# One projection for keys and values, and values made token-major by transposes, in an attention and feed-forward kernel

## What was changed

The weight is used as it is, 64 key columns and 64 value columns, so six matmuls of 256 columns give keys in rows 0-63 and values in rows 64-127. ScalarE copies this result to a tile kvT, subtracting the null value from the value rows, and signals that the bank is free. It then rounds the key rows twice, into the upper and lower half of the key tile, and VectorE makes the low part in two instructions. After the six transposes of pair 1 (in step 2 of the batch) TensorE transposes the two halves of kvT into a spare part of the same two banks, and ScalarE and VectorE each copy one half of the values from there behind their copy of the probabilities. The transposes of pair 2 wait for those copies.

```diff
-        wkv_h, wkv_l = sb("wkv_h", [P, KD, 3 * DH], F32R), sb("wkv_l", [P, KD, 3 * DH], F32R)
-        wk_h, wk_l, wv_h, wv_l = (wkv_h[:, :, 0:P], wkv_l[:, :, 0:P], wkv_h[:, :, P:], wkv_l[:, :, P:])
+        wkv_h, wkv_l = sb("wkv_h", [P, KD, 2 * DH], F32R), sb("wkv_l", [P, KD, 2 * DH], F32R)
...
-        v_next = sb("v_next", [P, TT, DH])
+        kvT = sb("kvT", [P, N])
+        kv_bias = sb("kv_bias", [P, 1])
...
-                    sp.dma_start(wkv_raw[:, :, DH:], wkv_rows).then_inc(wkv_in, 16)
-                    sp.dma_start(wkv_raw[:, :, 0:DH], wkv_rows[:, :, 0:DH]).then_inc(wkv_in, 16)
+                    sp.dma_start(wkv_raw[:, :, :], wkv_rows).then_inc(wkv_in, 16)
...
                 elif kind == "KV":
+                    if first:
+                        act.wait_ge(kv_zero, 1)
+                        act.wait_ge(kv_biased, 1)
+                    else:
+                        act.wait_ge(trans_done, PAIRS * (c - 1) + 2)
+                        act.wait_ge(k_ready, c)
+                    a.activation(kvT[:, :], G_ps[bank][:, 0:N], ACT.Identity,
+                                 bias=kv_bias[:, :]).then_inc(kvT_done, 1)
+                    act.wait_ge(kvT_done, c + 1)
                     if not first:
                         act.wait_ge(scores_done, H * c)
-                    a.activation(k_h[:, 1:C1], G_ps[bank][:, 0:N], ACT.Copy).then_inc(k_hi, 1)
+                    for r in (0, DH):
+                        i = a.activation(k_h[r:r + DH, 1:C1], kvT[0:DH, :], ACT.Copy)
+                    i.then_inc(k_hi, 1)
...
                 a.activation(pT[:, 2 * (p % 4), :], T_ps[0][:, 0:N + P], ACT.Copy).then_inc(pT_even, 1)
+                if p == 1:
+                    if not (isinstance(b, int) and b == 0):
+                        act.wait_ge(pv_done, COUPLES * b)
+                    a.activation(v_live[:, 0, :], T_ps[0][:, N + P + DH:N + 2 * P], ACT.Copy).then_inc(v_ready, 1)
...
                 elif kind == "KV":
                     dve.wait_ge(k_hi, c + 1)
-                    v.tensor_tensor(k_l[:, 1:C1], bank[:, 0:N], view(k_h[:, 1:C1]), ALU.subtract
-                                    ).then_inc(k_ready, 1)
-                    if not first:
-                        dve.wait_ge(v_ready, c)
-                    for t in range(TT):
-                        i = v.tensor_tensor(v_next[:, t, :], bank[:, N + t * DH:N + (t + 1) * DH],
-                                            nv_row[:, :], ALU.subtract)
-                    i.then_inc(kv_ready, 1)
+                    for r in (0, DH):
+                        i = v.tensor_tensor(k_l[r:r + DH, 1:C1], kvT[0:DH, :], view(k_h[0:DH, 1:C1]), ALU.subtract)
+                    i.then_inc(k_ready, 1)
...
+                if p == 1:
+                    if not (isinstance(b, int) and b == 0):
+                        dve.wait_ge(pv_done, COUPLES * b)
+                    v.tensor_copy(v_live[:, 1, :], T_ps[1][:, N + P + DH:N + 2 * P]).then_inc(v_ready, 1)
...
-            def take_values(b):
-                if not (isinstance(b, int) and b == 0):
-                    dve.wait_ge(pv_done, COUPLES * b)
-                dve.wait_ge(kv_ready, b + 1)
-                v.tensor_copy(v_live[:, :, :], v_next[:, :, :]).then_inc(v_ready, 1)
...
                     for kd in range(KD):
-                        three(bank[:, 0:N], wk_h[:, kd, :], wk_l[:, kd, :], xT_h[:, kd, :], xT_l[:, kd, :],
-                              kd == 0, kd == KD - 1)
-                    for t in range(TT):
-                        rows = slice(t * P, (t + 1) * P)
-                        for kd in range(KD):
-                            last = three(bank[:, N + t * DH:N + (t + 1) * DH], xT_h[:, kd, rows],
-                                         xT_l[:, kd, rows], wv_h[:, kd, :], wv_l[:, kd, :],
-                                         kd == 0, kd == KD - 1)
+                        last = three(bank[:, 0:N], wkv_h[:, kd, :], wkv_l[:, kd, :], xT_h[:, kd, :],
+                                     xT_l[:, kd, :], kd == 0, kd == KD - 1)
...
+                if p == 2:
+                    pe.wait_ge(v_ready, TT * (b + 1))
                 pe.wait_ge(even_done, n + 1)
...
+                    if p == 1:
+                        pe.wait_ge(kvT_done, b + 1)
+                        last = nc.tensor.transpose(T_ps[i][:, N + P:N + 2 * P], kvT[:, i * P:(i + 1) * P],
+                                                   ident[:, :])
```

More of the change, by code:

```diff
@@ L189, in build @@
         out_sb = sb("out_sb", [P, TT, DIM])
[L190 to L193, removed]
+        row_sb = sb("row_sb", [P, 2 * DIM])
+        gout_row, b2_row = row_sb[:, 0:DIM], row_sb[:, DIM:2 * DIM]
+        wkv_raw = sb("wkv_raw", [P, KD, 2 * DH])
         col_sb = sb("col_sb", [P, 3 * KD + FM + 2])
@@ L225, in build @@
         wkv_hi, wkv_done = sem("wkv_hi"), sem("wkv_done")
+        kv_zero, kv_biased, kvT_done = sem("kv_zero"), sem("kv_biased"), sem("kvT_done")
         chunk_deq, chunk_hi = sem("chunk_deq"), sem("chunk_hi")
@@ L243, in build @@
         q_hi, k_hi, nk_hi = sem("q_hi"), sem("k_hi"), sem("nk_hi")
-        q_ready, kv_ready, xT_split, hT_split = (
-            sem("q_ready"), sem("kv_ready"), sem("xT_split"), sem("hT_split"))
+        q_ready, xT_split, hT_split = sem("q_ready"), sem("xT_split"), sem("hT_split")
         a_normed, u_ready, out_ready = sem("a_normed"), sem("u_ready"), sem("out_ready")
         emptied = {"F2": out_ready, "W": a_normed, "X": xT_split, "Q": q_ready, "HT": hT_split,
-                   "F1": u_ready, "KV": kv_ready, "BT": b1_done}
+                   "F1": u_ready, "KV": kvT_done, "BT": b1_done}
         x_stats, x_aggr, x_vare, x_rstd, xn_ready = (
@@ L545, in batch @@
                     g.memset(maskrow[:, 0:CS:C0], 0.0).then_inc(mask_edge, 1)
+                    g.memset(kv_bias[0:DH, :], 0.0).then_inc(kv_zero, 1)
                     g.memset(ident[:, :], 0.0).then_inc(ident_zero, 1)
@@ L721, in batch @@
                     act.dma_start(bias[:, lo:hi, :], bias_rows[:, lo:hi, :]).then_inc(bias_in[0], 16)
-                    act.dma_start(row_sb[:, :], rows.broadcast_to([P, 2 * DIM + DH])).then_inc(rows_in, 16)
+                    act.dma_start(row_sb[:, :], rows.broadcast_to([P, 2 * DIM])).then_inc(rows_in, 16)
                     act.wait_ge(cols_in, 16)
                     a.activation(k_h[:, 0:C1 + 1:C1], nk_col.broadcast_to([P, 2]), ACT.Copy).then_inc(nk_hi, 1)
-                    act.wait_ge(wkv_in, 32)
+                    a.activation(kv_bias[DH:P, :], nv_col[DH:P, :], ACT.Copy, scale=-1.0).then_inc(kv_biased, 1)
+                    act.wait_ge(wkv_in, 16)
                     for kd in range(KD):
@@ L1037, in batch @@
                         x_norm(b)
-                    if p == 2 and attends(b):
-                        take_values(b)
                     if inside(b, 1, B):
@@ L1242, in values @@
                 if q % COUPLES == 0:
-                    pe.wait_ge(v_ready, b + 1)
+                    pe.wait_ge(v_ready, TT * (b + 1))
                 pe.wait_ge(pT_even, 2 * n + 2)
@@ L1338 @@
                                    col(np.tile(null_v, 2))], axis=1),
-        "rows": np.concatenate([v["cond_g_out"], v["ffn_fc2_bias"], null_v])[None, :],
+        "rows": np.concatenate([v["cond_g_out"], v["ffn_fc2_bias"]])[None, :],
     }
```

## The computation

```python
xn = layernorm(x, g_in)                       # (8, 256, 256)
q  = (xn @ Wq) * DH ** -0.5                   # 16 heads of DH = 64
kv = xn @ Wkv                                 # Wkv: (256, 128)
k, v = kv[..., :64], kv[..., 64:]             # one head of each
k = concat([null_k, k]); v = concat([null_v, v])
attn = softmax(where(mask & causal, q @ k.T + bias, -big))
out = layernorm((attn @ v) @ Wo, g_out)
h = layernorm(out) * gamma + beta
result = x + out + 0.5 * (silu(h @ W1 + b1) @ W2 + b2)
```

## Baseline

| | before |
|---|---|
| time of the profiled execution | 433.66 us (span 431.9 us) |
| PE busy | 392.9 us (91%) |
| POOL busy | 333.4 us (77%) |
| DVE busy | 305.2 us (71%) |
| ACT busy | 287.2 us (66%) |
| PE in the chain that ended last | 58% |
| POOL in that chain | 16% |
| DVE in that chain | 12% |

### One profiled run, no edit

One profiled execution on the slowest core, in us unless ns is written; L12 is line 12 of the kernel. 1 busy time (PEld: TensorE's weight loads), 2 busy tenths in 40 slices (PEclk: granted clock), 3 DMA queues, 4 the chain that ended last, 5 costly groups with the idle time before them and its releaser, 6 DMA issues.

```text
span 431.9 us, 11215 instructions
## 1 busy us (share of the span) xinstructions
PE 392.9 (91%) x3500; PEld 351.0 (81%) x3500; DVE 305.2 (71%) x1052; ACT 287.2 (66%) x873; POOL 333.4 (77%) x401
## 2 busy tenths in 40 slices
PE   5686987979999999999899999999999999798995
PEld 5675876959789987989799987998798979677985
DVE  2578996666876788577876788487866786556554
ACT  3385797667784878477875878478856795467122
POOL 4269737688996899769987899779976999578243
PEclk9578998989999999999999999999999999969999
DMA  6482331000000100010100110010000010000000
GB/s 209 172 307 99 105 117 29 25 2 2 27 3 11 41 27 0 0 49 0 27 0 12 36 27 0 0 49 27 0 0 24 0 27 2 26 0 26 2 25 26
DMA packets 13036, 16.86 MB, mean 39 GB/s; under 512 B 2384, under 2 KB 11344, under 8 KB 12880
## 3 DMA queue, kind: packets, MB, share of 16 engines
q1 hardware_dynamic: 12432, 15.78, 11.2%
q10 hardware_dynamic: 576, 0.73, 0.5%
HBM read 14.41 MB, written 2.10 MB: 38 GB/s over the span
## 4 chain that ended last, share of the span: by engine, by line
PE 58%; POOL 16%; DVE 12%; issue 9%; ACT 2%; DMA 2%; DVEq 0%; POOLq 0%; SPq 0%; ACTq 0%
PE G_ps L1120 12%; PE G_ps L1122 10%; PE G_ps L1121 10%; PE O_ps L1251 8%; PE S_ps L1217 8%; PE T_ps L1232 7%; POOL score L528 5%; POOL score L489 4%; POOL y_l L519 3%; DVE score L943 2%; DMA scratch<-in_wq 2%; DVE pT L967 2%; POOL x_rs L493 1%; DVE o_l L973 1%; DVE x_st L916 1%
## 5 line engine op out<-in xcount | busy, mean ns | idle before, releaser
L657 ACT ACTIVATE score<-score,neg_max 128x129 f32<-128x129 f32 (+1 forms) x256 | 113.4, 446 | 18.1 <-DVE neg_max L943 17.1
L489 POOL TENSOR_TENSOR score<-maskrow,bias 128x386 f32<-128x386 f32 x128 | 120.6, 963 | 3.6 <-PE T_ps L1232 1.9
L528 POOL TENSOR_SCALAR score<-score,rdenom 128x128 f32<-128x128 f32 x112 | 91.6, 828 | 22.1 <-DVE rdenom L951 21.6
L943 DVE CUSTOM_DVE_ANT_0 score<-S_ps,score 128x129 f32<-128x129 f32 (+1 forms) x256 | 76.3, 353 | 39.8 <-PE S_ps L1217 21.0
L666 ACT ACTIVATE score<-score,rdenom 128x128 f32<-128x128 f32 (+1 forms) x128 | 51.1, 448 | 35.1 <-DVE rdenom L951 35.1
L1232 PE MATMUL T_ps<-ident,score 128*128 128x128 f32 x384 | 55.3, 282 | 17.6 <-POOL score L528 13.2
L1232 PEld LDWEIGHTS T_ps<-ident,score 128*128 128x128 f32 x384 | 43.8, 144 | 22.5 <-issue 21.4
L1251 PE MATMUL O_ps<-pT,v_live 128*64 128x256 f32 (+1 forms) x512 | 52.0, 348 | 0.0
L657 ACT ACTIVATION_READ_ACCUMULATOR score<-score,neg_max 128x1 f32 x256 | 48.2, 188 | 0.0
L1217 PE MATMUL S_ps<-k_h,q_h 64*128 64x130 f32 (+1 forms) x256 | 43.4, 335 | 5.2 <-DVE neg_max L943 3.0
L1251 PEld LDWEIGHTS O_ps<-pT,v_live 128*64 128x64 f32 x512 | 33.5, 144 | 16.2 <-issue 6.5
(11 more groups left out here) (113 smaller groups left out, 1147.0 us busy)
## 6 DMA issues: line engine op xcount, KB each, us to landing
xs<-in_x SPq DMA_DIRECT2D x8, 256.0 KB, 3.0
scratch<-in_q SPq DMA_DIRECT2D x4, 512.0 KB, 3.5
scratch<-in_s SPq DMA_DIRECT2D x4, 512.0 KB, 4.8
scratch<-in_x SPq DMA_DIRECT2D x8, 256.0 KB, 2.7
out_rows<-out_sb SPq DMA_DIRECT2D x16, 128.0 KB, 1.7
bias<-in_bias_rows SPq DMA_DIRECT2D x1, 1544.0 KB, 7.5
scratch<-in_wo SPq DMA_DIRECT2D x2, 512.0 KB, 3.6
bias<-in_bias_rows SPq DMA_DIRECT2D x1, 772.0 KB, 10.6
```

Of the source, the lines that this page charges most:

```text
L489: g.tensor_tensor(score[:, h % RING, :], maskrow[:, :], bias[:, h, :], ALU.subtract).then_inc(score_bias, 1)
L528: i = g.tensor_scalar(score[:, s, c:c + w], score[:, s, c:c + w], rdenom[:, s, qt:qt + 1], None, ALU.mult)
L657: a.activation(score[:, s, c:c + w], score[:, s, c:c + w], ACT.Exp, bias=neg_max[:, s, qt:qt + 1], scale=-1.0, accum_out=denom[:, s, qt:qt ...
L943: v.tensor_tensor_reduce(out=score[:, s, c:c + w], in0=S_ps[i][:, s0:s0 + w], in1=score[:, s, c:c + w], scale=1.0, scalar=3.0e38, op0=ALU. ...
```

## Timing with the edit

The kernel now needs 1.1% more time.

The change made the kernel slower: 435.63 us (median of 18 runs, 434.79 to 440.33) against 432.33 us (18 runs, 428.43 to 434.16). The medians lie 3.3 us apart, 0.8%. The ratio taken over all the runs is 1.0108, with a 95% interval of 1.0081 to 1.0135, which would be 4.7 us of 432.33 us. Both say slower; whether it is slower by more than 1% they leave open. The point of the forecast, 434.0 us, was low by 1.6 us, and the measured time lies inside its range.

A forecast was written before the change was run, and what follows sets the result against it. GpSimd was taken to bound the stretch around the value matmuls, TensorE to pace step 2. 433.3 + 2.2 (transposes) + 0.6 (keys) - 1.7 (start) = 434.4 us; predicted 434.0 us, range 430.5 to 437.5.

The forecast's parts named there:

- The saved matmuls give nothing in a steady batch: Twelve value matmuls, about 1.3 us a batch, stand where GpSimd bounds; removing them only lengthens TensorE's wait: no gain.
- The prediction's way to a gain: GpSimd's instructions shorten, so 1.1 us net a batch comes through in six batches and the start: about 425.5 us.
- The added transposes cost what they take: Step 2, where TensorE sets the pace: two added transposes cost 0.28 us a batch, 8 x 0.28 = +2.2 us.
- the key path: More ScalarE copies and VectorE subtractions delay the keys; GpSimd's queue absorbs most: +0.1 us a batch, +0.6 us.
- the lateness it foresaw: Key readiness moves from 296.7 to about 298 us in a middle batch, and step 0's scores wait for it.
- The start gains: Kernel start, low clock: 2.6 us of matmuls less, 1.2 us of copies and subtractions more, smaller first load: -1.7 us.
- The sum: Whole kernel: 433.3 + 2.2 + 0.6 - 1.7 = 434.4 us; the first batch may take or give 0.5 us.

## Looking back

### Why the prediction was right about the direction and too small in size

The main cause: the low part of the keys (the keys less their rounded high part) is now made by two VectorE subtractions whose inputs both lie in SBUF, beside a GpSimd queue that is full at that point. The pair takes 1.43 us in a steady batch and 0.85 us where GpSimd is idle, GpSimd's additions beside it grow from 1.84 to 2.06 and from 0.73 to 0.91 us, and as GpSimd bounds that stretch, the batch grows. With the subtractions reading PSUM in place of the SBUF copy, and the projection's bank held until they are done, but all else as in the changed kernel, a batch fell from 48.14 to 47.58 us (47.38 us before the change). That kernel took 432.22 us where the kernel before took 431.58 us on the same occasion, 1.0015 times as long (0.9986 to 1.0044); the whole change measured 1.0108 times (1.0081 to 1.0135).

The Trainium skill, page "SBUF — State Buffer", section "Who interferes with whom", says that a VectorE instruction with two SBUF inputs contends with a GpSimd instruction that reads SBUF, and that one with at most one such input, outside the two-port modes, doesn't. The traces agree: 1.43 us for the pair of subtractions with both inputs in SBUF, 0.85 us with one in PSUM, beside the same GpSimd addition.

Point by point:

- **The saved matmuls give nothing in a steady batch.** The prediction said that the 1.3 us of TensorE's work in step 7 stand in a stretch that GpSimd bounds, and would only lengthen TensorE's wait. This held. With ten of the twelve matmuls left out of the kernel before and nothing else changed, a batch stayed at 47.38 us, the wait ahead of step 0's transposes grew from 0.48 to 1.64 us, and the kernel took 429.92 us against 431.58 us, with an interval of 0.9931 to 1.0002 on the ratio. The prediction's way to a gain was that GpSimd's instructions would shorten as VectorE's fall elsewhere, and let TensorE's saving through. In the changed kernel one of them did shorten (1.06 to 0.73 us), but the next one grew by more (1.51 to 2.00 us).
- **The added transposes cost what they take.** The prediction had 0.28 us a batch and 2.2 us in all, since step 2 is paced by TensorE. Two transposes alone, added to the kernel before, measured 0.22 us a batch and 2.0 us in all (433.55 against 431.58 us). The size per batch was too high by a quarter: it divided a duration of 0.85 us by six, though the six overlap. In the kernel with the two added, it is 0.33 us from the start of three transposes to the start of the added one behind them (172.36 to 172.69 us), and 0.11 us from there to the next (172.69 to 172.80 us).
- **The step that failed: the key path was sized at +0.1 us a batch, +0.6 us in all.** It took the one subtraction of 0.43 us as becoming two such subtractions and let GpSimd's queue absorb the rest. It asked when the keys would be ready, and not what the new operands would do to the engine beside them. Measured, the stretch that GpSimd bounds grew by 0.54 us a batch. That the keys are late was foreseen, by 1.3 us where 2.0 us was measured, and the lateness it foresaw was nearly harmless: with the subtractions reading PSUM the keys were 1.45 us late, TensorE still waited 0.85 us for them ahead of step 0's scores, and the batch was only 0.20 us longer than before. With the key path alone put into the kernel before, a batch took 48.13 us and the kernel 437.54 us, against 431.58 us (ratio 1.0124, 1.0073 to 1.0175, 4 runs); up to 0.21 us of that batch's growth belongs to a wait of GpSimd for VectorE which the changed kernel doesn't have.
- **The start gains.** The prediction had -1.7 us. The first scores started 1.74 us earlier (16.20 against 17.94 us), and ScalarE's first copy of probabilities 2.0 us earlier (25.21 against 27.23 us). That lead held to 56.75 against 58.79 us, and at 68.00 against 67.77 us it was gone. In between the keys of the second batch are made, and the pair of subtractions took 2.60 us there. With the subtractions on PSUM it took 0.85 us, and the same stretch lost 1.1 us in place of 2.3 us. At the step 1 transposes about 118 us the changed kernel was ahead by 0.66 us (117.39 against 118.05 us). So the term was near the mark for the first scores and not for the kernel. How much of the lead is the change's own stays open, since each of these is one execution and TensorE's granted clock differed: 0.63 and 0.69 in the second and third ten microseconds before, 0.85 and 0.81 after.
- **The sum.** From the step 1 transposes at about 118 us to the step 0 transposes at about 350 us, five batches, the changed kernel fell from 0.66 us ahead to 3.24 us behind (352.35 against 349.11 us), nearly all of it the five times 0.76 us of a steady batch. In the last batch and behind it 1.3 us came back, so that the two profiled executions differ by 1.9 us. About 1.0 us of this came in a stretch in which the granted clock was 0.91 before and 0.96 after (350 to 390 us). The profiled execution of before was itself 1.3 us above its median. So the profiles bear out the growth of the steady batches, and no run here divides the rest of the 3.3 us.
- **How near the number came.** The forecast counted from 433.3 us, the median of three runs; with 18 runs it is 432.33 us. The change forecast was thus +0.7 us by its point (434.0 us) and +1.1 us by its sum (434.4 us; the 0.4 us between them has no reason given), and +3.3 us was measured between the medians, or 4.7 us by the ratio. That the point missed by only 1.6 us owes 1.0 us to the base, which is luck. The term of the key path alone was 2.6 us too small (6 x 0.54 = 3.2 us against 0.6 us).

### What to carry to other kernels

A share of 91% busy is no proof that work taken from an engine is worth anything (here TensorE's, in the kernel before): look for the queue that runs without a gap across the place where the work stood, and for the wait that ends it. On TensorE, 1.1 us less in one step was worth nothing to a batch, and 0.22 us more in another cost its full length. And where an operand moves from PSUM to SBUF, price the instruction by where its operands lie and by what GpSimd does beside it, and price GpSimd's instruction as well, above all where GpSimd's queue is full.

### What the runs showed of the hardware

- Half of the partitions did not make ScalarE's copy shorter: that of 64x256 from SBUF took 418 ns in the median, that of 128x256 from PSUM 366 ns in the kernel before. The two differ in where they read too, so the rows don't show what each difference costs. Two half-height copies took 0.85 us where one full-height one took 0.37 us. VectorE's subtraction in 64 rows with one input in PSUM took 419 ns, against 426 ns in 128 rows.
- The same VectorE instruction in 64x256, both inputs in SBUF, lasted between 418 and 1454 ns within one execution of the changed kernel (sixteen of them), with a median of 997 ns; with one input in PSUM all sixteen lay between 417 and 421 ns.
- VectorE's product for the hidden layer (512 columns, both inputs in SBUF) took 1.23 us before and 0.69 us after in the same step of the batch, as it moved by about 1.8 us against GpSimd's instructions, from beside two additions to beside the normalisation; GpSimd's normalisation at the same time went from 1.51 to 2.00 us, and the addition before it from 1.06 to 0.73 us. In the kernel with the subtractions on PSUM the same exchange is seen (0.71, 1.94 and 0.74 us) and GpSimd's stretch from the mask addition to the hidden layer's next low part is 10.93 us long (202.90 to 213.83) against 10.98 us before (201.66 to 212.64), so here a shift went with a trade of time between the two engines and lost none. This reading rests on the times alone; no run moved that product and nothing else.
